# The end of a layer's attention: where the root of the variances and the first normalisation stand on ScalarE

## The chip, the cores and the metric

The kernel runs on one core of one Trainium2 chip. The metric is the device time of one execution in microseconds (us). Before the change it was 770.95 us, the median of three runs (770.76 to 773.18).

## The reference, cut to what matters

The program is two transformer layers over 16 sequences of 256 tokens of 128 numbers (4096 tokens). Each layer normalises its input and adds an attention and a mixture of eight experts to it.

```python
x = L0_attn_h
xn = _layernorm(x, axis=-1)                      # (x - mean) / sqrt(var + 1e-5)
x = x + _L0_attn_ref(xn, ...) + _L0_ffn_ref(xn, ...)   # softmax attention, 16 heads; top-2 experts
xn = _layernorm(x, axis=-1)
x = x + _L1_attn_ref(xn, ...) + _L1_ffn_ref(xn, ...)   # retention with decay, 8 heads; top-p experts
```

The change concerns the second `_layernorm`: its square root needs the variances of the sum of layer 0, and its normalised rows are the first input of layer 1. In layer 0 each head's weights are `softmax(scores / sqrt(128))`, computed with an exponential.

## The kernel before, in words

Every engine (TensorE, VectorE, ScalarE, GpSimd, which the profile calls POOL, and SyncE for transfers) has its own instruction list, written by hand, and works it off in order. Engines wait for one another on semaphores that count.

The attention of layer 0 has 64 groups of four heads of one sequence (`G0` is 64; a sequence has four groups). All engines run through the same slots, numbered 0 to 69: 64 slots for the groups and six more (`TAIL0`) in which the last groups are finished and layer 1 begins. In slot n TensorE makes the scores of group n, ScalarE takes their exponential into `probs` (line 877), POOL cuts off the masked corners (`early_cut`, `late_cut`, line 682), and TensorE weighs the values of group n-2 with them (`weigh`, lines 1683 and 1688). What comes out is copied from PSUM to `o_ring` by ScalarE in slot n+3 (`evacuate`, line 847, semaphore `o_evac`). TensorE turns that copy (`turn_out`, line 1796), VectorE divides it by the sums of the exponentials into `wv_tok` (`divide`, lines 1326 and 1328), and when a sequence's four groups are there, TensorE turns all its heads (`turn_heads`, line 1803), ScalarE copies these to `wvn` (`put_heads0`, line 859), TensorE multiplies by the output weights (line 1809) and VectorE adds the result to `x` (`add_attention`, line 1336).

The normalisation of layer 1 runs in the same slots. In slot 62 VectorE puts the variances of the first three quarters of the tokens together (`variance_of`, lines 1250 and 1252). ScalarE takes their root (`deviation1`, line 920), for which it loads another table of functions than for the exponential. VectorE then makes the reciprocal and the shift (`shift_of`, lines 1310 and 1312, in its slot 64, behind the division of group 60 and ahead of that of group 61). ScalarE normalises two tiles of the first sequence (`normalise`, line 928, into `xn_ring`), TensorE transposes them in slot 65, behind the weighing of group 63 (`transposes`, line 1757), ScalarE and VectorE split the result into two parts (`x_hl`, lines 933 and 1317), and TensorE begins the products of layer 1 (`products`, line 1763) after the last addition of layer 0.

TensorE's waits at this place are these. `turn_heads` of sequence 14 stands first in slot 64 and waits until `o_evac` counts 62 copies, that is, until group 61 is copied, and until 60 divisions are done. The weighing of group 62 behind it waits for the two heads copies in `wvn`. The weighing of group 63 waits for the copy of group 62. The order on ScalarE is set by the function `slot(g)` alone: in each slot first the copy of group n-3, then heads copies if there are any, then the exponential if there is a group n, and then the extra steps that the change moves.

Of the kernel before, what the change touches and what calls it, by code (L numbers as in the profile page):

```python
# [36 lines left out]
G0 = B * H0 // GH  # L37
# [32 lines left out]
def build(nc, a, out):  # L70
    ctx = ExitStack()
    with ctx:
# [213 lines left out]
        def num(g): return g[0] * RING + g[1]  # L286
        def div(g, by): return g[0] * (RING // by) + g[1] // by
        def plus(g, k): return g[0], g[1] + k
        def at(g, size): return g[1] % size
# [23 lines left out]
        def heads_turned(b, t):  # L313

            return 4 * b + 8 + (t if b < B - 2 else 0)
# [9 lines left out]
        def past(g, n):  # L325

            return not known(g) or num(g) >= n
# [7 lines left out]
        def within(g, total):  # L335

            return not known(g) or num(g) < total
# [460 lines left out]
        def _(act):  # L798
# [38 lines left out]
            def negate_max(g):  # L837
                act.wait_ge(mtr_done, num(g) + 1)
                if past(g, 4):
                    act.wait_ge(mrow_in[at(g, 4)], div(g, 4) * 16)  # L840
                nc.scalar.activation(m_neg[:, at(g, 4), :], ps_m, ACT.Copy, scale=-1.0).then_inc(mneg_done, 1)  # L841

            def evacuate(g):
                act.wait_ge(pv_done, num(g) + 1)
                if past(g, 2):
                    act.wait_ge(o_turned, num(g) - 1)
                nc.scalar.activation(o_ring[:, at(g, 2), :], ps_o, ACT.Copy).then_inc(o_evac, 1)

            def mark_tokens(n):

                act.wait_ge(tiles_marked, n + 1)
                some = slice(n * NT // 2, (n + 1) * NT // 2)
                nc.scalar.activation(of_tile[:, some, 0, :], in_tile[:, some, :], ACT.Copy, scale=places[:, P + 2 * NT:P + 2 * NT + 1]).then_inc(tiles_known, 1)

            def put_heads0(b, t):
                act.wait_ge(wv_mm, 2 * b + t + 1 if b < B - 2 else 2 * b + 2)
                if b >= 2:
                    act.wait_ge(wo_mm, b - 1)
                nc.scalar.activation(wvn[:, b % 2, t * P:(t + 1) * P], ps_heads(t if b >= B - 2 else 0), ACT.Copy).then_inc(wvn_done, 1)  # L859
# [4 lines left out]
            def slot(g):  # L864
                if within(plus(g, 2), G0):
                    negate_max(plus(g, 2))
                if past(g, 3) and within(plus(g, -3), G0):
                    evacuate(plus(g, -3))
                for b in range(B):
                    for t in range(TB):  # L870
                        if heads_turned(b, t) == num(g):
                            put_heads0(b, t)
                if within(g, G0):
                    act.wait_ge(st_done, num(g) + 1)
                    if past(g, 3):
                        act.wait_ge(pv_done, num(g) - 2)
                    nc.scalar.activation(probs[:, at(g, HELD), :, :], ps[:, 3:6, :], ACT.Exp, scale=float(D) ** -0.5)\  # L877
                      .then_inc(exp_done, 1)
                if 0 <= num(g) - MARK < 4:
                    mark_tokens(num(g) - MARK)  # L880
                if num(g) == G0 - 1:
                    deviation1(1, EARLY)
                if num(g) == G0:
                    act.wait_ge(rstd_ready, B + 2)
                    normalise(0, 0)
                if num(g) == G0 + 2:
                    normalise(1, 1)
                if num(g) == G0 + 3:
                    high_x(0, 0)
                if num(g) == LAST:  # L890
                    normalise(2, 0)
                    high_x(1, 1)
                if num(g) == COUNT + 1:
                    act.wait_ge(pick_d, 1)
                    nc.scalar.activation(r_s[:, 1, 0, :], r_s[:, 0, 0, :], ACT.Exp).then_inc(pick_e, 1)
# [22 lines left out]
            def deviation1(n, tiles):  # L918
                act.wait_ge(var_ready, n)
                nc.scalar.activation(std[:, tiles], var[:, tiles], ACT.Sqrt).then_inc(std_ready, 1)  # L920

            def normalise(b, u):

                if not isinstance(b, int) or b >= 7:
                    act.wait_ge(rstd_ready, B + 4)
                for t in range(TB):
                    n = b * TB + t
                    nc.scalar.activation(xn1_ring[:, u, t, :], x[:, ds(n, 1), :].rearrange("p o c -> p (o c)"), ACT.Identity,
                                         bias=shift[:, ds(n, 1)], scale=rstd[:, ds(n, 1)]).then_inc(xn_second, 1)

            def high_x(b, v):
                act.wait_ge(tr_done, B + b + 1)
                nc.scalar.activation(r32(x_hl[:, 0, ds(b * S, S)]), ps_t1(v % 2), ACT.Copy).then_inc(xh_put, 1)

            run_groups(slot, middle, TAIL0)

            def parts(b, v):
# [1146 lines left out]
```

## Time and profile before

| | before |
|---|---|
| runs | 770.95 us median of 3 (770.76 to 773.18) |
| profiled execution, its own time | 769.98 us |
| its span, first to last instruction | 768.1 us |
| mean granted TensorE clock | 0.992 |
| TensorE matmul busy | 704.7 us (92%) |
| VectorE busy | 547.3 us (71%) |
| ScalarE busy | 419.5 us (55%) |
| POOL busy | 327.5 us (43%) |

The span is what the trace shows of one execution; the execution's own time is 1.9 us longer. The page ranks engines by busy time and then follows, back from the last instruction, what released each step: that chain shows which engine sets the end. In the timeline a row is an instruction or a run of like ones, with its start in the span, its length, its engine and its line. The idle time before it and what ended that idle time stand in brackets. The names in a row are those of the program: `o_ring<-ps` is a copy from PSUM to `o_ring`. PEclk is the clock that TensorE was granted, as a share of 2.4 GHz.

### The profile page before, as it was taken

How to read it: one execution, taken by the hardware profiler on the slowest of the kernel's cores; microseconds unless marked ns; L12 is line 12 of the kernel's file. 1: busy time of each engine (PE TensorE's matmuls, PEld its weight loads, DVE VectorE, ACT ScalarE, POOL GpSimd, SP SyncE). 2: the span in 40 equal slices, each digit the busy share in tenths (PEclk: the TensorE clock that was granted, in tenths of full speed). 3: DMA queues.
4: the chain of work that ended last, by engine and by line, in shares of the span. 5: the costliest groups of instructions: out<-in, count | busy, mean ns of one | idle time of the engine just before them, and what ended most of it. 6: DMA issues, size and time to landing. Idle time of an engine off the chain costs nothing.

```text
span 768.1 us, 17690 instructions
## 1 busy us (share of the span) xinstructions
PE 704.7 (92%) x6133; PEld 526.7 (69%) x6133; DVE 547.3 (71%) x1053; ACT 419.5 (55%) x802; POOL 327.5 (43%) x433
## 2 busy tenths in 40 slices
PE   5787788998899978979898999999999999999997
PEld 4643445556755537756666888888888888888885
DVE  6878997885688856779886766666666666666665
ACT  5745665776577768667664444444444444444442
POOL 3765644783758860147694641212122222222222
PEclk9999999999999999999999999999999999999999
DMA  6974655431144420011113511112121211211100
GB/s 190 265 231 140 174 149 199 152 103 43 54 127 125 131 84 1 9 36 57 57 44 117 152 55 55 55 41 67 42 68 42 66 43 53 56 51 59 41 15 14
DMA packets 63796, 66.51 MB, mean 87 GB/s; under 512 B 6513, under 2 KB 41841, under 8 KB 63729
## 3 DMA queue, kind: packets, MB, share of 16 engines
q1 hardware_dynamic: 62128, 63.23, 27.5%
q0 software_dynamic: 1024, 2.12, 1.1%
q8 instruction: 42, 0.69, 0.4%
q10 hardware_dynamic: 576, 0.27, 0.1%
q14 instruction: 26, 0.21, 0.1%
HBM read 47.46 MB, written 17.99 MB: 85 GB/s over the span
## 4 chain that ended last, share of the span: by engine, by line
PE 75%; DVE 10%; ACT 5%; issue 4%; DMA 3%; POOL 2%; SPq 0%; ACTq 0%; POOLq 0%; DVEq 0%
PE ps L1763 25%; PE ps L1992 22%; DVE m L1241 3%; PE ps L1876 3%; PE ps L1683 3%; PE ps L1587 3%; DMA qk_parts<-qk_p 2%; PE ps L1796 2%; PE ps L1831 2%; PE ps L1597 2%; PE ps L1593 2%; PE ps L1897 1%; PE ps L1601 1%; PE ps L1688 1%; PE ps L1580 1%
## 5 line engine op out<-in xcount | busy, mean ns | idle before, releaser
L963 ACT ACTIVATE f_h<-ps 128x512 fp32r<-128x512 f32 x256 | 153.3, 599 | 197.7 <-PE ps L1763 197.7
L1463 DVE SCALAR_TENSOR_TENSOR f_l<-ps,f_h 128x512 fp32r<-128x512 f32 x256 | 175.9, 691 | 112.5 <-ACT f_h L963 111.3
L1763 PE MATMUL ps<-x_hl,w_h 128*128 (+1 forms) x512 | 200.3, 391 | 0.0
L783 POOL TENSOR_TENSOR acc<-acc,yt 128x512 f32<-128x512 f32 x55 | 70.9, 1289 | 249.8 <-DVE yt L1501 249.8
L877 ACT ACTIVATE probs<-ps 128x1536 f32<-128x1536 f32 x64 | 92.8, 1450 | 33.9 <-PE ps L1606 33.3
L1763 PEld LDWEIGHTS ps<-x_hl,w_h 128*128 128x128 f32 x512 | 96.1, 188 | 19.6
L682 POOL TENSOR_SCALAR_AFFINE_SELECT probs<-probs 128x512 f32<-128x512 f32 x128 | 78.4, 637 | 59.9 <-ACT probs L877 59.6
L1992 PE MATMUL ps<-f_l,w_h 128*128 128x512 f32 x256 | 99.8, 390 | 1.4 <-DVE f_l L1463 1.4
L1992 PE MATMUL ps<-f_h,w_h 128*128 128x512 f32 x256 | 99.7, 390 | 0.0
L1763 PE MATMUL ps<-x_hl,w_l 128*128 (+1 forms) x256 | 99.6, 389 | 0.0
L1992 PE MATMUL ps<-f_h,w_l 128*128 128x512 f32 x256 | 99.6, 389 | 0.0
L1241 DVE TENSOR_REDUCE m<-ps 128x4 f32<-128x1024 f32 x64 | 78.0, 1219 | 8.0 <-PE ps L1597 7.8
L1992 PEld LDWEIGHTS ps<-f_l,w_h 128*128 128x128 f32 x256 | 48.0, 188 | 11.8 <-DVE f_l L1463 1.8
L1992 PEld LDWEIGHTS ps<-f_h,w_l 128*128 128x128 f32 x256 | 48.1, 188 | 10.0
L1992 PEld LDWEIGHTS ps<-f_h,w_h 128*128 128x128 f32 x256 | 48.1, 188 | 10.0
L1763 PEld LDWEIGHTS ps<-x_hl,w_l 128*128 128x128 f32 x256 | 48.1, 188 | 9.6
L1234 DVE TENSOR_REDUCE m<-ps 128x4 f32<-128x512 f32 x64 | 43.5, 680 | 0.0
L1410 DVE TENSOR_TENSOR sc<-ps,upto 128x1024 f32<-128x1024 f32 x32 | 37.8, 1219 | 7.6 <-PE ps L1876 7.2
L1501 DVE SCALAR_TENSOR_TENSOR yt<-ps,b,gate_b 128x512 f32<-128x512 f32 x56 | 41.6, 743 | 1.4 <-PE ps L1992 1.4
L1683 PE MATMUL ps<-probs,v_ring 128*16 128x256 f32 x512 | 40.8, 390 | 0.8 <-ACT wvn L859 0.7
L1587 PE MATMUL ps<-mask_qk,ident_h 128*128 128x256 bf16 x128 | 25.1, 277 | 15.1 <-DVE m L1241 13.1
L841 ACT ACTIVATE m_neg<-ps 8x128 bf16<-8x128 f32 x64 | 17.0, 266 | 35.3 <-PE ps L1669 34.9
(225 smaller groups left out, 1329.5 us busy)
## 6 DMA issues: line engine op xcount, KB each, us to landing
gate_b<-gate_rows SPq DMA_DIRECT2D x64, 256.0 KB, 3.3
qk_parts<-qk_p SPq DMA_DIRECT2D x16, 512.0 KB, 3.9
k_st<-qk_parts SPq DMA_DIRECT2D x64, 96.0 KB
q_st<-qk_parts SPq DMA_DIRECT2D x64, 96.0 KB
y_tok<-zero SPq DMA_DIRECT2D x8, 512.0 KB, 2.7
w_raw<-in_w_e SPq DMA_DIRECT2D x16, 256.0 KB, 2.8
x_rows<-xn_rows SPq DMA_DIRECT2D x8, 260.0 KB, 4.2
w_up<-in_w_up SPq DMA_DIRECT2D x8, 256.0 KB, 2.9
```

What stands on the lines that cost most here:

```text
L682: nc.gpsimd.affine_select(tiles, tiles, pattern=[[0, GH], [1, P]], compare_op=ALU.is_ge, fill=0.0, base=0, channel_multiplier=-1)\
L783: nc.gpsimd.tensor_tensor(acc[:, :], acc[:, :], yt[:, e % 2, :], ALU.add).then_inc(summed, 1)
L877: nc.scalar.activation(probs[:, at(g, HELD), :, :], ps[:, 3:6, :], ACT.Exp, scale=float(D) ** -0.5)\
L963: nc.scalar.activation(r32(f_h[:, m % 4, :]), ps[:, m % 4, :], ACT.Relu).then_inc(f_hi, 1)
L1234: nc.vector.tensor_reduce(m8[:, at(g, 2), :, 0], ps[:, first, :].rearrange("p (h k) -> p h k", h=GH), AX.X, ALU.max).then_inc(early_max, 1)
L1241: nc.vector.tensor_reduce(m8[:, at(g, 2), :, 1], ps[:, first + 1:first + 3, :].rearrange("p c (h k) -> p (c h) k", h=2), AX.X, ALU.max).th ...
L1463: nc.vector.scalar_tensor_tensor(out=r32(f_l[:, m % 4, :]), in0=ps[:, m % 4, :], scalar=0.0, in1=f_h[:, m % 4, :], op0=ALU.max, op1=ALU.su ...
L1501: nc.vector.scalar_tensor_tensor(out=acc[:, :] if e == 0 else yt[:, e % 2, :], in0=ps[:, 4 + e % 2, :], scalar=b2[:, e:e + 1], in1=gate_b[ ...
L1587: nc.tensor.matmul(scores_at(g)(c).rearrange("p (h k) -> p h k", h=2)[:, :, P:S], ident_h[:, :], mask_qk[:, :].unsqueeze(1).broadcast_to([ ...
L1683: nc.tensor.matmul(ps_o[32 * h:32 * h + 2 * HD0, :], v_ring[:, u, 0, k * GH + h, :], probs[:, at(g, HELD), 1 + h // 2, h % 2 * S:(h % 2 + ...
L1763: last = nc.tensor.matmul(dst, r32(lhs[i]), r32(rhs[j]), start=(k == 0), stop=(k == 2))
L1992: last = nc.tensor.matmul(ps[:, 4 + e % 2, :], r32(w[i]), r32(fs[:, m % 4, :]), start=(c == 0 and k == 0), stop=(c == FC - 1 and k == 2))
```

## The change

Two conditions in ScalarE's `slot(g)` get another slot number. `deviation1` for the first three quarters of the tokens moves from the end of slot 63 to the end of slot 64, and the normalisation of the first sequence, with its wait for the reciprocal and the shift, from the end of slot 64 to the end of slot 65. Nothing else is changed.

```diff
                 if 0 <= num(g) - MARK < 4:
                     mark_tokens(num(g) - MARK)
-                if num(g) == G0 - 1:
+                if num(g) == G0:
                     deviation1(1, EARLY)
-                if num(g) == G0:
+                if num(g) == G0 + 1:
                     act.wait_ge(rstd_ready, B + 2)
                     normalise(0, 0)
                 if num(g) == G0 + 2:
```

ScalarE's instructions at the end of the attention, before. The row of `probs` is the exponential of group 63; the rows of `o_ring` are the copies of groups 60 (first row), 61, and 62 with 63; `wvn` are the heads of sequence 14; `std` is the root, and `xn_ring` the normalisation of the first sequence.

```order
L847 ACTIVATE o_ring<-ps 128x256 [waits o_turned,pv_done]
L877 ACTIVATE probs<-ps 128x1536 [waits pv_done,st_done]
L920 ACT_TABLE_LOAD
L920 ACTIVATE std<-var 128x24 [waits var_ready]
L847 ACTIVATE o_ring<-ps 128x256 [waits o_turned,pv_done]
L859 ACTIVATE wvn<-ps 128x128 [waits wo_mm,wv_mm] x2
L928 ACTIVATE xn_ring<-x,shift,rstd 128x128 [waits rstd_ready]
L928 ACTIVATE xn_ring<-x,shift,rstd 128x128
L847 ACTIVATE o_ring<-ps 128x256 [waits o_turned,pv_done] x2
```

The same place in the changed kernel, from the copy of group 60 to that of group 63:

```order
L847 ACTIVATE o_ring<-ps 128x256 [waits o_turned,pv_done]
L877 ACTIVATE probs<-ps 128x1536 [waits pv_done,st_done]
L847 ACTIVATE o_ring<-ps 128x256 [waits o_turned,pv_done]
L859 ACTIVATE wvn<-ps 128x128 [waits wo_mm,wv_mm] x2
L920 ACT_TABLE_LOAD
L920 ACTIVATE std<-var 128x24 [waits var_ready]
L847 ACTIVATE o_ring<-ps 128x256 [waits o_turned,pv_done]
L928 ACTIVATE xn_ring<-x,shift,rstd 128x128 [waits rstd_ready]
L928 ACTIVATE xn_ring<-x,shift,rstd 128x128
L847 ACTIVATE o_ring<-ps 128x256 [waits o_turned,pv_done]
```

The copy of group 61 and the two heads copies now stand ahead of the table load and the root, and the copy of group 62 ahead of the normalisation. The instructions of the other engines stand as before.

## Rows read from the trace of the kernel before

**Rows 1.** The page: busy times (section 1) and the chain that ended last (section 4).

```profile
PE 704.7 (92%) x6133; PEld 526.7 (69%) x6133; DVE 547.3 (71%) x1053; ACT 419.5 (55%) x802; POOL 327.5 (43%) x433
...
PE 75%; DVE 10%; ACT 5%; issue 4%; DMA 3%; POOL 2%; SPq 0%; ACTq 0%; POOLq 0%; DVEq 0%
```

**Rows 2.** Waits, 276 to 286 us: who waited for whom, total, times, longest.

```profile
PE ps L1803 <- ACT o_ring L847: 2.7, 1, 2.7
```

**Rows 3.** Timeline, 276 to 286 us: start, length, engine, line, operation, idle time before.

```profile
277.16 0.62 PE L1683 MATMUL ps<-probs,v_ring 128*16 128x256 f32 x8
277.27 1.45 ACT L877 ACTIVATE probs<-ps 128x1536 f32<-128x1536 f32 x1 [0.44 <-PE ps L1606]
277.32 1.22 POOL L682 TENSOR_SCALAR_AFFINE_SELECT probs<-probs 128x512 f32<-128x512 f32 x2
...
277.60 0.40 PE L1688 MATMUL ps<-probs,v_ring 128*16 128x128 f32 x8
...
278.13 0.23 DVE L1328 TENSOR_TENSOR wv_tok<-ps,rden 128x64 f32<-128x64 f32 x1
```

**Rows 4.** Chain of waits, 276 to 292 us: start, length, what.

```profile
278.73 1.28 ACT L920
...
280.67 0.44 PE ps L1803 x2
...
291.96 0.38 PE ps L1763
```

**Rows 5.** The same timeline, from the root on.

```profile
280.03 0.22 ACT L920 ACTIVATE std<-var 128x24 f32<-128x24 f32 x1
280.16 0.36 ACT L847 ACTIVATE o_ring<-ps 128x256 f32<-128x256 f32 x1
...
280.67 0.42 PE L1803 MATMUL ps<-ident,wv_tok 128*128 128x128 f32 x2 [2.66 <-ACT o_ring L847]
280.77 0.72 POOL L665 TENSOR_TENSOR x<-x,xn_rows 128x256 f32<-128x256 f32 x1
...
281.13 0.45 ACT L859 ACTIVATE wvn<-ps 128x128 f32<-128x128 f32 x2 [0.60 <-PE ps L1803]
...
281.72 1.05 PE L1683 MATMUL ps<-probs,v_ring 128*16 128x256 f32 x8 [0.38 <-ACT wvn L859]
281.76 0.29 DVE L1310 RECIPROCAL rstd<-std 128x24 f32<-128x24 f32 x1
282.09 0.18 DVE L1312 SCALAR_TENSOR_TENSOR shift<-moments,rstd 128x24 f32<-128x24 f32 x1
...
282.31 0.88 ACT L928 ACTIVATE xn_ring<-x,shift,rstd 128x128 f32<-128x128 f32 x2 [0.73 <-DVE shift L1312]
282.52 0.67 PE L1688 MATMUL ps<-probs,v_ring 128*16 128x128 f32 x8
...
284.91 0.44 PE L1757 MATMUL ps<-ident,xn_ring 128*128 128x128 f32 x2
```

**Rows 6.** Stretches of 2 us, TensorE: length, busy (instructions), granted clock, DMA.

```profile
278.00:280.00 2.00, 0.00 (x1) 1.00 0.04 13
280.00:282.00 2.00, 0.96 (x8) 0.79 0.03 8
282.00:284.00 2.00, 2.00 (x22) 0.50 0.00 0
284.00:286.00 2.00, 2.00 (x24) 0.85 0.02 4
298.00:300.00 2.00, 0.71 (x6) 1.00 0.00 0
342.00:344.00 2.00, 1.99 (x45) 0.65 0.49 138
344.00:346.00 2.00, 2.00 (x31) 0.50 0.00 0
```

**Rows 7.** Timeline of TensorE, 298 to 303 us: a pause at full clock.

```profile
300.07 0.44 PE L1757 MATMUL ps<-ident,xn_ring 128*128 128x128 f32 x2 [1.36 <-ACT xn_ring L928]
```

## The prediction

> **What bounds the kernel now.** I read the shares and the chain of the page first. TensorE is busy for 92% of the span and holds 75% of the chain that ended last, ScalarE 5% and VectorE 10% [rows 1]: what a ScalarE edit is worth is the time by which TensorE starts earlier, not time that ScalarE saves. Then I read the waits of the stretch from 276 to 286 us, the seam between the two layers. The one long TensorE wait for another engine there is 2.7 us, once, for ScalarE's copy into o_ring at line 847 [rows 2]. Last comes the timeline, which shows the cause [rows 3, 5]. ScalarE ends its last exponential at 278.72 (277.27 plus 1.45). Then stand a table load of 1.28 us and the root at 280.03, and only then, at 280.16, the copy of group 61. Its input had long been ready: the weighing of group 61 ended at 278.00 (277.60 plus 0.40). TensorE resumes at 280.67, 0.15 us after that copy ends, with the two turns of heads that the copy holds up. In the chain of waits the load stands at 278.73 and those turns at 280.67 [rows 4].
>
> A second effect lies behind this pause. The granted clock is 1.00 from 278 to 280 us, 0.79 from 280 to 282, 0.50 from 282 to 284 and 0.85 from 284 to 286 [rows 6], so the work behind the pause runs at the lower level, 1.2 GHz. The weighing of group 62 takes 1.47 us from 281.72 to 283.19 [rows 5]; that of group 61, at the full clock, took 0.84 us from 277.16 to 278.00 [rows 3].
>
> **The change part by part.** No instruction is added or taken away; ScalarE's load, root, one copy, two heads copies and one pair of normalisations stand in another order, and the other four engines keep their rows. No DMA issue moves. So only waits are to be worked out.
>
> First, the copy of group 61 now stands directly behind the exponential. In the rows before, it started 0.09 us ahead of the modelled end of the root in front of it (280.03 plus 0.22), so it should start between 278.63 and 278.73; I take 278.65. TensorE followed the copy's start by 0.51 us (280.67 less 280.16) [rows 5]; it should now start the heads' turns at 279.16, 1.5 us earlier. Its other wait, for the division of group 59 on VectorE, ended at 278.36 [rows 3], so nothing holds it to the old time.
>
> Second, the heads copies follow 0.46 us behind the turns, as before, at 279.62, and end at 280.07; the weighing of group 62 follows 0.59 us behind their start (281.72 less 281.13) [rows 5], at 280.21. POOL's masks for group 62 ended at 278.54 [rows 3] and don't hold it.
>
> Third, the load now stands behind the heads copies: 280.07 plus 1.28 plus 0.22 for the root gives 281.57 [rows 4, 5]. Queued behind it on ScalarE is the copy of group 62, which TensorE needs before it weighs group 63. What releases that copy depends on the clock, which the trace of before can't show for a pause half as long. At the lower level the weighing of group 62 ends 1.47 us behind its start, at 281.68, later than the root: the load is hidden behind TensorE's own work, and all that follows keeps the 1.5 us. At the full clock, with 0.84 us, it would end at 281.05, and the copy would wait for the root, until about 281.48. Then the load costs 0.4 us of what the clock gives back.
>
> Fourth, VectorE. The reciprocal of the root came at 281.76, 1.5 us behind the root's end, because TensorE's late turns held up a division that stands ahead of it; that division now comes 1.5 us earlier, ahead of the root, and the reciprocal waits on the root alone. The trace of before doesn't show this hand-over bare. The shift's hand-over the other way took 0.04 us (282.27 to 282.31), the copy's to TensorE 0.15; I take 0.08, nearer the smaller, as that row is between the same two engines. The reciprocal is then at 281.65, the shift at 281.98, the normalisation at 282.20 (0.22 us behind, as before) and ended at 283.08 [rows 5]. What waits in VectorE's queue behind it is the division of group 61, which nobody wants before 283.
>
> Fifth, the transposes of the first normalised rows, where the gain can be read off; before they began at 284.91 [rows 5]. At the lower clock they keep the 1.5 us and begin at 283.4, and the normalisation has been ready for 0.3 us. At the full clock the weighing of group 63 is done at 281.48 + 0.36 + 0.15 + 0.84 = 282.83 (copy, hand-over, weighing), and the transposes wait for the normalisation until 283.08 + 0.15 = 283.23: a gain of 1.7.
>
> From there the work is the same in the same order: TensorE, VectorE and the last heads copies up to the products at line 1763 at 291.96 [rows 4]. Of what these steps need from POOL, the last addition ended at 281.49 [rows 5], 10 us before the products. So I let the gain pass to the end. The sum is between 1.5 and 1.7 us; I take 1.6. Against the profiled execution's own 769.98 us that is 768.4; that execution lies 0.97 us below the median of 770.95, and against the median it is 769.3.
>
> **The rivals.** (a) The gain lands, and a later stretch at the lower clock goes as well. There is one from 342 to 346 us, which costs 0.35 of 2 us plus 0.50 of 2 us, 1.7 us [rows 6]. The whole second layer starts 1.6 us earlier, and what the clock does there need not stay where it was. That is 3.3 us: 767.6. For it: TensorE paused for 1.36 us ahead of 300.07 [rows 7] at a granted clock of 1.00 [rows 6], so a pause alone doesn't fix a fall. Against: the work around 342 us is not changed.
>
> (b) The same with the other sign: one such stretch more, 1.7 us, in the products from 292 us on, where TensorE is the bound. It takes all of the gain back: 771.0, no change.
>
> (c) The switch of tables costs more behind a heads copy than behind the exponential, because the engine first has to end what it has in hand. If it took twice its 1.28 us, the root would end at 282.85 and the transposes start at 284.51: a gain of 0.4, 770.5. Against it: the load started 0.01 us behind the exponential's end, and the root 0.02 us behind the load [rows 3 to 5], so none of this shows before. The Trainium skill, ScalarE: Activation LUTs, section What ACT_TABLE_LOAD costs, puts a drain of about 1.38 us beside the load; the trace before, with 1.28 for all of it, doesn't agree, and by that rule the time would be an estimated 770.6.
>
> (d) The change does nothing: TensorE's pause ends on something other than the copy. For it speaks only that releasers are inferred; the 0.15 us between the copy's end and the start speak against. 770.95.
>
> (e) Slower: the first normalisation becomes the bound. It stands behind one copy and one load more than before. The point from which it loses is a root 1.7 us later than 281.57, since then the transposes start behind 284.91. If the copies that change sides needed tables of their own, two more loads of 1.28 us would stand ahead of the root: 2.56 us late, transposes at 285.79, a loss of 0.9, 771.8. Against: the order of the changed kernel has one load there.
>
> **How the numbers follow.** The forecast has 0.62, (a) 0.17, (b) 0.11, (c) 0.03, (d) 0.04, (e) 0.03. The predicted time is 769.3. The forecast's own range, with the uncertain median, is 768.4 to 770.2; with (a) and (b) the range is 767.5 to 771.3. About 0.3% (2.3 us) is what a measurement can tell from no change, so the limits are 768.6 and 773.3. Faster is most of (a), 0.16, and the low end of the forecast, 0.10: 0.26. Slower is (e) or (b) with a second stretch, or a median as high as the slowest run before (773.18): 0.06. Same is the rest, 0.68.
>
> **What would show it right or wrong.** In the profile of the changed kernel TensorE's wait for line 847 should be near 1.1 us instead of 2.7; the heads' turns should start 0.45 us behind the exponential's end instead of 1.95; the load should stand beside the weighing of group 62; the transposes of line 1757 should start 4.7 us behind the exponential's end instead of 6.2. If the copy of group 62 is released by TensorE, the load is hidden; if it follows the root directly, the load shows. A granted clock of 1.00 right through would go with the case of 1.7. The prediction is wrong if the transposes start less than 1 us earlier, or if they do and the products from 292 us on don't.

## The result and the profile after

The changed kernel ran in 770.25 us, the median of 18 runs (767.63 to 773.16), against 773.1 us for 18 runs of the kernel before beside it (770.76 to 774.42). The ratio is 0.9966, with a 95% interval of 0.9953 to 0.9979: 2.6 us faster, between 1.6 and 3.6. A second set of ten runs gave 0.9975 (0.9957 to 0.9993). The forecast was 769.3 us against a median of 770.95, a gain of 1.6 us, at the lower end of what was measured. The time is 0.05 us above the forecast's own range (768.4 to 770.2) and inside the wider one. That it came within 1 us is in part luck: the median of three runs that it started from was 2.15 us below that of 18, and its gain was about 1 us too small; the two errors go against each other.

The page after; the first line is that of the busy times, the second the chain that ended last. They answer to [rows 1].

```profile
PE 703.9 (92%) x6133; PEld 526.3 (69%) x6133; DVE 546.6 (71%) x1053; ACT 419.5 (55%) x802; POOL 327.7 (43%) x433
...
PE 75%; DVE 9%; issue 5%; ACT 4%; DMA 3%; POOL 2%; SPq 1%; ACTq 0%; POOLq 0%; DVEq 0%
```

Nearly nothing moves in such totals: 0.8 us less of TensorE's busy time, and a point less of ScalarE and of VectorE in the chain. The span went from 768.1 to 765.3 us. The change is seen in the waits and the timeline of the seam. First the wait that answers to [rows 2], in the stretch from 276 to 286 us:

```profile
PE ps L1803 <- ACT o_ring L847: 1.1, 1, 1.1
```

Then the timeline of the changed kernel there (start, length, engine, line, operation, idle time before and its releaser), to be read against [rows 3, 5]. The last exponential ends at 279.09 in this execution (277.64 plus 1.45), 0.37 us later than in the one before; that shift was there long before the seam, so all times below are counted from that end.

```profile
277.64 1.45 ACT L877 ACTIVATE probs<-ps 128x1536 f32<-128x1536 f32 x1 [0.44 <-PE ps L1606]
...
278.99 0.38 ACT L847 ACTIVATE o_ring<-ps 128x256 f32<-128x256 f32 x1
...
279.51 0.42 PE L1803 MATMUL ps<-ident,wv_tok 128*128 128x128 f32 x2 [1.13 <-ACT o_ring L847]
...
280.43 1.28 ACT L920 ACT_TABLE_LOAD   x1
...
280.56 0.62 PE L1683 MATMUL ps<-probs,v_ring 128*16 128x256 f32 x8 [0.39 <-ACT wvn L859]
...
281.73 0.22 ACT L920 ACTIVATE std<-var 128x24 f32<-128x24 f32 x1
281.86 0.36 ACT L847 ACTIVATE o_ring<-ps 128x256 f32<-128x256 f32 x1
281.98 0.30 DVE L1310 RECIPROCAL rstd<-std 128x24 f32<-128x24 f32 x1 [1.31 <-ACT std L920]
...
282.32 0.62 PE L1683 MATMUL ps<-probs,v_ring 128*16 128x256 f32 x8 [0.55 <-issue]
...
282.54 0.88 ACT L928 ACTIVATE xn_ring<-x,shift,rstd 128x128 f32<-128x128 f32 x2 [0.32 <-DVE shift L1312]
...
283.51 0.41 PE L1757 MATMUL ps<-ident,xn_ring 128*128 128x128 f32 x2 [0.35 <-issue]
```

The pause of TensorE is 1.13 us instead of 2.66. The load stands beside the weighing of group 62. The copy of group 62 starts without an idle time in its row, right behind the root: the load shows there, and TensorE has 0.55 us of idle time ahead of the weighing of group 63. The transposes start 4.42 us behind the exponential's end; in [rows 5] it was 6.19. That is 1.77 us, and it reaches the products unchanged: the scaling of the first product on VectorE (line 1368) starts 11.34 us behind the exponential's end instead of 13.10.

The clock of the changed kernel in stretches of 2 us (length, TensorE's busy time, granted clock, DMA) answers to [rows 6]:

```profile
280.00:282.00 2.00, 1.38 (x20) 1.00 0.03 8
282.00:284.00 2.00, 1.33 (x20) 1.00 0.01 4
...
336.00:338.00 2.00, 2.00 (x36) 0.56 0.03 9
338.00:340.00 2.00, 2.00 (x20) 0.59 0.02 4
...
342.00:344.00 2.00, 2.00 (x45) 1.00 0.00 0
344.00:346.00 2.00, 1.63 (x31) 1.00 0.22 52
```

At the seam the clock stays at 2.4 GHz. In the second layer's attention it falls at 336 us instead of 342, and there the changed kernel gains another 1.4 us in the two profiled executions: the scalings of the heads on VectorE (line 1389) start 1.37 us earlier up to 342 us, 2.34 us at 348 and 2.78 from 362 on; most of that comes where the clock was low before. So the 2.8 us between the two spans are 1.76 at the seam, 1.4 behind it, less the 0.37 of the late start.

### The profile page after: what moved, and what is told of

The parts are those of the page before. It is cut to its first block, busy times and chain, and to the rows that moved or that the text cites. A ratio compares the mean times of both kernels' runs of the same rounds, so it can differ in the third digit from the quotient of the medians.

```text
span 765.3 us, 17690 instructions
## 1 busy us (share of the span) xinstructions
PE 703.9 (92%) x6133; PEld 526.3 (69%) x6133; DVE 546.6 (71%) x1053; ACT 419.5 (55%) x802; POOL 327.7 (43%) x433
## 4 chain that ended last, share of the span: by engine, by line
PE 75%; DVE 9%; issue 5%; ACT 4%; DMA 3%; POOL 2%; SPq 1%; ACTq 0%; POOLq 0%; DVEq 0%
PE ps L1763 25%; PE ps L1992 22%; PE ps L1876 3%; DVE m L1241 3%; PE ps L1683 3%; PE ps L1587 3%; PE ps L1796 2%; PE ps L1831 2%; PE ps L1593 2%; PE ps L1597 2%; PE ps L1897 1%; DMA qk_parts<-qk_p 1%; PE ps L1601 1%; PE ps L1688 1%; PE ps L1580 1%
```

## The experiments

Twelve experiments ran, on nine kernels. For the profiled execution of each, the table gives what can be counted from the end of the last exponential (its start plus 1.45): the start of the first transposes (line 1757), the start of the first product's scaling (line 1368), the end of the span, and the granted clock from 280 to 300 us. The last column is the ratio of the times to the kernel before with its interval.

| kernel | transposes | scaling | end | clock 280-300 | ratio of the times |
|---|---|---|---|---|---|
| before | 6.19 | 13.10 | 489.4 | 0.91 | 1 |
| before, second (e6) | 6.36 | 13.27 | 488.8 | 0.91 | 1.0 (0.9984 to 1.0017) |
| before, third (e9) | 6.68 | 14.57 | 490.2 | 0.74 | 0.9992 (0.9974 to 1.0009) |
| changed | 4.42 | 11.34 | 486.2 | 1.00 | 0.9966 (0.9953 to 0.9979) |
| changed, second (e10) | 4.43 | 11.34 | 486.0 | 1.00 | 0.9975 (0.9957 to 0.9993) |
| e1 root alone moved | 5.47 | 12.50 | 488.3 | 0.91 | 1.0 (0.9982 to 1.0017) |
| e2 normalisation alone moved | 6.68 | 14.66 | 490.4 | 0.74 | 1.0002 (0.9983 to 1.0021) |
| e3 before, no load | 4.81 | 12.71 | 488.3 | 0.83 | 0.9967 (0.9949 to 0.9985) |
| e4 changed, no load | 3.63 | 10.54 | 489.7 | 1.00 | 0.9963 (0.9946 to 0.998) |
| e5 before, TensorE busy | 5.60 | 12.50 | 491.2 | 1.00 | 1.0013 (0.9988 to 1.0038) |
| e11 the same, second | 5.60 | 12.81 | 488.8 | 0.91 | 1.0012 (0.9988 to 1.0035) |
| e7 before, steps filled | 6.42 | 13.34 | 488.3 | 0.91 | 0.9978 (0.9964 to 0.9991) |
| e8 changed, steps filled | 4.43 | 11.31 | 486.5 | 1.00 | 0.9935 (0.9914 to 0.9956) |
| e12 the same, second | 4.43 | 11.34 | 486.7 | 1.00 | 0.9948 (0.9932 to 0.9964) |

**e1, the root alone.** Both conditions then name the same slot, so the normalisation stands ahead of the copy of group 62.

```diff
-                if num(g) == G0 - 1:
+                if num(g) == G0:
                     deviation1(1, EARLY)
```

> Only the root moves behind the copy of group 61; the first normalisation stays ahead of the copy of group 62. The theory (TensorE waits for the copies, and each of the two moves frees one copy): TensorE's pause shrinks from 2.7 to 1.1 us as with both moves, the clock does not fall, but the copy of group 62 now waits for the normalisation and starts about 4.3 us behind the end of the last exponential instead of 2.8, so the transposes of the first rows start 5.6 to 5.7 us behind it: before 6.19, with both moves 4.42. Gain at the seam about 0.5 us of the 1.76. The rival (the root alone makes the gain, the normalisation's place is idle): transposes at 4.4, gain 1.7 us.

Its timeline, from the normalisation to the transposes:

```profile
283.53 0.88 ACT L928 ACTIVATE xn_ring<-x,shift,rstd 128x128 f32<-128x128 f32 x2 [0.59 <-DVE shift L1312]
284.32 0.36 ACT L847 ACTIVATE o_ring<-ps 128x256 f32<-128x256 f32 x1
284.78 0.63 PE L1683 MATMUL ps<-probs,v_ring 128*16 128x256 f32 x8 [2.01 <-issue]
...
285.55 0.44 PE L1757 MATMUL ps<-ident,xn_ring 128*128 128x128 f32 x2
```

The copy of group 62 follows the normalisation at 4.24 us, and TensorE, which had lost its first long pause, gets a new one of 2.01 us ahead of the weighing of group 63. The transposes come at 5.47 instead of 5.6: the theory of the copies holds, the rival (4.4) falls. The theory was wrong on the clock, which falls all the same, at 290 us, in the products. The times show no gain at all, though the seam is 0.7 us shorter; what takes that back in the runs is not shown.

**e2, the normalisation alone.**

```diff
-                if num(g) == G0:
+                if num(g) == G0 + 1:
                     act.wait_ge(rstd_ready, B + 2)
```

> Only the normalisation moves behind the copy of group 62; the root stays ahead of the copy of group 61. The theory: the pause stays at 2.7 us, the clock falls behind it as before, and the copy of group 62 is released by TensorE at the lower clock anyway; transposes at 6.0 to 6.2 us behind the exponential's end, gain 0 to 0.2 us, or 0.5 us if the clock should not fall in the profiled execution. The rival (the normalisation ahead of the copy is what costs): transposes near 5.2, gain 1 us.

The pause is the old one, and nothing is gained: 6.68, later than the 6.0 to 6.2 expected, in an execution whose clock was at 0.74 from 280 to 300 us, as in the third execution of before. The rival (5.2) falls. Neither move by itself shows a gain in the times (1.0 and 1.0002, each within 0.2%), both together give 0.9966: the first takes the pause ahead of the heads' turns, and only the second keeps it from coming back one copy later.

**e3, before without the load.** A plain copy stands in the root's place; the root is left out.

```diff
-                nc.scalar.activation(std[:, tiles], var[:, tiles], ACT.Sqrt).then_inc(std_ready, 1)
+                nc.scalar.activation(std[:, tiles], var[:, tiles], ACT.Copy if n == 1 else ACT.Sqrt).then_inc(std_ready, 1)
```

> The order of before, but the root of the first three quarters of the tokens is left out: a plain copy stands in its place, so that no table load stands there (the normalised values are wrong by that). The theory (the load of 1.28 us makes the long pause): TensorE's pause is 1.3 to 1.5 us, the clock stays at 1.00, the transposes start 4.6 us behind the exponential's end, a gain of 1.6 us of before's 6.19. The rival (the place in the queue matters, not the load): transposes later than 5.5.

```profile
281.66 0.42 PE L1803 MATMUL ps<-ident,wv_tok 128*128 128x128 f32 x2 [1.24 <-ACT o_ring L847]
...
284.53 1.05 PE L1683 MATMUL ps<-probs,v_ring 128*16 128x256 f32 x8 [0.40 <-issue]
...
285.94 0.69 PE L1757 MATMUL ps<-ident,xn_ring 128*128 128x128 f32 x2
```

The pause is 1.24 us with the old order: it was the load that made it long. The times gain as much as by the change (0.9967). The transposes come at 4.81, near the 4.6 of the theory. But the expected clock of 1.00 was wrong: the weighing of group 63 takes 1.05 us, since the clock had fallen, after a pause hardly longer than that of the changed kernel.

**e4, the changed order without the load** (the same edit in the changed kernel; the root is left out).

> The changed order, with the same plain copy in place of the root (the root is left out). It shows what the moved load still costs. The theory: the copy of group 62 is then released by TensorE at 2.4 us behind the exponential instead of by the root at 2.77, the normalisation starts at 2.7 instead of 3.45, and the transposes start at 3.7 to 3.8 instead of 4.42: the load still costs 0.6 to 0.7 us. The rival (the load is hidden behind TensorE's work in the new place): transposes at 4.3 to 4.4, nothing gained.

```profile
282.31 0.39 ACT L847 ACTIVATE o_ring<-ps 128x256 f32<-128x256 f32 x1 [0.93 <-PE ps L1688]
282.60 0.87 ACT L928 ACTIVATE xn_ring<-x,shift,rstd 128x128 f32<-128x128 f32 x2
...
283.57 0.44 PE L1757 MATMUL ps<-ident,xn_ring 128*128 128x128 f32 x2
```

Now TensorE releases the copy of group 62, and the transposes start at 3.63: in the changed kernel the load still costs 0.8 us at the seam. It is not hidden, and the rival falls. The times don't show it (0.9963 beside 0.9966): 0.8 us are 0.1%, and the interval is over 0.3% wide. The late end of its profiled execution (489.7) comes from longer stretches at the lower clock in the second layer, where the clock is 0.50 from 342 to 346 and from 368 to 374 us.

**e5 and e11, before with a busy TensorE.** In slot 64 ten matmuls of constants run ahead of the heads' turns. The two added lines move later line numbers by 2.

```diff
+                if n == G0:
+                    keep_on(0, 10)
                 for b in range(B):
                     if attention_added(b) == n:
```

> The kernel before, with ten matmuls of constants on TensorE (128 by 512, into a bank that nobody reads) at the start of slot 64, so that TensorE is busy in most of the pause that the root makes; the order of ScalarE is that of before. It separates the wait from the fall of the clock. The theory (the fall costs, but part of it is given back because the copy of group 62 then waits for the normalisation): the clock stays at 1.00 from 278 to 286 us, the weighing of group 62 takes 0.84 us instead of 1.47, the copy of group 62 follows the normalisation at about 4.4 us behind the exponential's end, and the transposes start at 5.7 instead of 6.19: a gain of 0.45 us. The rival (the gain of the change is mostly the clock): transposes at 5.0 or earlier, gain 1.2 us or more.

```profile
280.11 2.33 PE L1564 MATMUL ps<-mask_qk,ident_h 128*128 128x512 bf16 x10
...
282.84 0.42 PE L1805 MATMUL ps<-ident,wv_tok 128*128 128x128 f32 x2 [0.40 <-ACT o_ring L847]
...
284.47 0.88 ACT L928 ACTIVATE xn_ring<-x,shift,rstd 128x128 f32<-128x128 f32 x2 [0.72 <-DVE shift L1312]
285.25 0.36 ACT L847 ACTIVATE o_ring<-ps 128x256 f32<-128x256 f32 x1
```

In e5 the clock stays up, the copy of group 62 then stands behind the normalisation at 4.36, and the transposes start at 5.60: 0.6 us better than before, as the theory had it (0.45), not 1.2. So of the 1.76 us in the first pair of profiles about 0.6 hang on the clock and 1.2 on the order.

> The kernel before with ten matmuls of constants in the pause, again. Its first execution had no fall at the seam and scaled the first product at 12.50 us behind the exponential, 0.6 to 0.8 ahead of before, but its runs were no faster and lost as much clock as those of before. The theory (the fillers keep the seam's clock up, and the loss of its runs lies elsewhere): 12.5 again, no stretch between 280 and 292 us, other stretches before or after. The rival (the fillers do not keep the clock up reliably): a stretch between 280 and 292 us, and the scaling at 13 or later.

The second execution has the same seam (transposes at 5.60) but a fall at 290 us, in the products, and the scaling comes at 12.81, between the two expectations. These fillers don't keep the clock up reliably, and the runs are no faster than before. In the profile of e5 part of the answer is seen: a stretch at 0.57 from 422 to 426 us, where the other profiles have none, and an end 1.8 us later than before. Why the 18 runs of this kernel have a mean span 1.5 us longer than those of before (772.04 against 770.57) at the same lost clock (9.2 and 9.1 us, as defined below) stays open.

**e6 and e9, the kernel before again.**

> The kernel before, unchanged, to see how its runs spread and where the stretches at the lower clock lie in another execution. The theory (these stretches do not keep to one place in the program): the stretch behind the seam is there again, since the pause is; those near 342 and 370 us lie elsewhere or are one more or fewer, the runs spread over some 3 us, and a higher mean clock goes with a shorter span. The rival (they belong to the place): the same starts within 0.5 us and a spread below 1 us. Ratio 1.000.

> The kernel before a third time, for another profiled execution. So far each execution in its order had a stretch at the lower clock behind the seam's pause (281.2 to 284.6 us, 282.3 to 285.7), and runs of it lose on average 2.9 us more of granted clock than runs of the changed kernel. The theory (the pause costs more than one such stretch on average, since the lower clock sometimes lasts into the products): a stretch behind the seam again, of 3.4 us or more, and the first product of layer 1 is scaled 13.1 us or more behind the exponential's end. The rival (one stretch and no more, the rest is chance elsewhere): 13.1 to 13.3 as in the first two.

The third execution of before, its clock in stretches of 2 us from 282 us on (its exponential ended at 282.29):

```profile
284.00:286.00 2.00, 1.57 (x12) 0.50 0.03 8
286.00:288.00 2.00, 2.00 (x26) 0.50 0.00 0
288.00:290.00 2.00, 2.00 (x21) 0.50 0.02 4
290.00:292.00 2.00, 1.02 (x9) 1.00 0.00 0
292.00:294.00 2.00, 1.12 (x6) 0.85 0.00 0
294.00:296.00 2.00, 2.00 (x12) 0.50 0.00 0
```

Here the lower clock lasts twice as long as in [rows 6], and it comes back in the products, where TensorE is the bound: the scaling starts at 14.57 instead of 13.10. All four profiled executions in the old order, e7 among them, have a stretch at the lower clock behind the pause. What it costs differs by 1.5 us from one to the next, and the execution that the prediction was read from has the least. The rival of e9 (13.1 to 13.3) falls. The stretch near 342 us was there in e6 too (343 to 347 us), 64 us behind the exponential's end in both; that near 370 us was not; the spread is 4.75 us (770.8 to 775.55). So neither theory of e6 holds whole: the first stretch nearly keeps its place, the second doesn't come each time.

**e10, the changed kernel again.**

> The changed kernel again, for another profiled execution. The theory (a pause of 1.1 us does not bring the clock down): 1.00 from 278 to 300 us, the transposes 4.42 us and the first product's scaling 11.3 us behind the exponential's end, within 0.05 us of the first profile; the stretches in the second layer's attention elsewhere than at 336 and 367 us, or one more or fewer. Ratio 0.996. The rival (that it stayed up was chance): a fall between 280 and 292 us and the scaling at 12.0 or later.

The seam is the same to 0.01 us, at a clock of 1.00, and the rival falls. The same seam stands in the executions of the changed order in e8 and e12. But the stretches in the second layer, which were expected elsewhere, are at the same place again:

```profile
336.00:338.00 2.00, 1.78 (x50) 1.00 0.39 126
338.00:340.00 2.00, 2.00 (x32) 0.58 0.01 5
...
368.00:370.00 2.00, 2.00 (x48) 0.76 0.00 0
370.00:372.00 2.00, 2.00 (x20) 0.50 0.22 57
```

The exponential ends 1.89 us later than in the first execution, and the stretches begin some 2 us later, so they lie 57 and 88 us behind it in both. In the three executions of before the first one lies 64 to 66 us behind it. The scalings of the heads run as in the first execution, 1.74 us ahead of before at first and 3.16 from 362 us on, both counted from the exponential's end. Over its own first stretch the changed kernel loses nothing of its lead (1.74 us ahead of it, 1.75 behind it), while before falls back by 1.0 us over its own, from 342 to 348 us. So the 1.4 us behind the seam are no chance of one execution: the place of the fall went with the order each time. Why a fall costs less at the earlier place is not shown.

**e7, e8 and e12, the second layer's steps filled.** Six matmuls of constants ahead of each turn, into the region that the turn overwrites, in the kernel before (e7) and the changed one (e8, e12).

```diff
-                pe.wait_ge(o1_evac, b + 1)
                 if b >= 1:
                     pe.wait_ge(ret_put, b)
+                for _ in range(6):
+                    nc.tensor.matmul(ps_r1.rearrange("p (h k) -> p h k", h=2), ident_h[:, :],
+                                     mask_qk[:, :].unsqueeze(1).broadcast_to([P, 2, P]), start=True, stop=True, skip_group_check=True)
+                pe.wait_ge(o1_evac, b + 1)
```

> The kernel before, with six matmuls of constants on TensorE ahead of each turn in the second layer's attention (into the region that the turn overwrites), where TensorE waits for a copy of ScalarE in each of 16 steps. The theory: the stretches at the lower clock between 325 and 400 us go, which cost before up to 1.4 us of the end; gain 0.5 to 1.5 us, and the runs spread less. The stretch behind the seam stays. The rival (the fillers delay the chain, or the falls there cost nothing): no change or slower by up to 1 us.

> The changed kernel with the same six matmuls in each step. If the part of the change's gain that does not lie at the seam is the clock's place in the second layer (3.2 us in the profiles, 1.76 at the seam), then between this kernel and the other with the fillers only the seam's 1.4 to 1.8 us remain, and both the seam and the steps keep a clock of 1.00: about 3 us under the kernel before. If it is something that the change itself does in the second layer, the difference of the two stays near 3 us.

> The changed kernel with the six matmuls in each step of the second layer's attention, again, for a narrower interval: its first runs were at 0.9935 of before, with few runs. The theory (it has neither the seam's falls nor those of the steps): ratio 0.993 to 0.995, no stretch at the lower clock between 270 and 760 us. The rival (chance in few runs): ratio of the changed kernel alone, 0.996.

The clock in e7: the seam of before, and then the steps:

```profile
284.00:286.00 2.00, 2.00 (x22) 0.50 0.01 4
286.00:288.00 2.00, 1.23 (x12) 0.95 0.00 0
334.00:350.00 16.00, 13.54 (x284) 1.00 0.16 52
350.00:366.00 16.00, 16.00 (x320) 1.00 0.16 53
```

And in e8 the seam and all of the second layer:

```profile
270.00:300.00 30.00, 22.82 (x247) 1.00 0.18 55
300.00:420.00 120.00, 110.27 (x1719) 1.00 0.17 49
420.00:540.00 120.00, 120.00 (x534) 1.00 0.25 70
```

The fillers take the falls of the steps away, in all three executions. In the profiles this helps the kernel before (e7 ends at 488.3, the three of before at 488.8 to 490.2) and not the changed one (e8 and e12 at 486.5 and 486.7, the two of the changed kernel at 486.2 and 486.0). With the fillers the change is worth 1.8 us from the exponential to the end (488.27 less 486.45; at the seam 13.34 less 11.31 is 2.0), not the 3.2 of the first pair. So the part behind the seam is what the falls cost at their places; nothing shows that the change does anything else there. The times of the same two kernels differ by more, 3.0 us (771.5 and 768.48), so that only the seam remains is shown by one pair of executions and not by the times.

The times of e8 (768.48 us, 6 runs) and e12 (769.32 us, 9 runs) are the lowest of all, at 0.9935 and 0.9948 of before. That they beat the changed kernel is not shown: the intervals overlap, and part of the difference lies outside the span. A run's own time is 2.53 us above its span in both kernels on average, but 1.74 in e7, e8 and e12, and 1.77 in e5 and e11; why is open. By mean spans, e8 and e12 are 0.55 us shorter than the changed kernel (767.31 and 767.86), less than their runs can tell from nothing.

**All runs together.** Each run has its span and its mean granted clock. Over the 112 runs of the kernel before that stand beside the experiments (e6 and e9 among them) the mean span is 770.57 us at a mean clock of 0.9882; over the 28 of the changed kernel it is 767.86 us at 0.9910. The clock that a run lost is one less its mean clock, times its span: 9.1 and 6.9 us. A straight line through all 225 runs, with an own level for each kernel, has a slope of 0.50: a run that loses 1 us more of clock is 0.50 us longer. Of the 2.7 us between the two means, 1.1 are then lost clock (0.50 times 2.2), and 1.6 remain for the order, where e5 left 1.2. This is a fit over runs, and not shown in any one of them; within single kernels the slope is between 0.45 and 0.75.

## Why the prediction was right or wrong

- **What bounds the kernel** was right: the pause of TensorE ended on the copy of group 61, and with the copy moved it shrank to 1.13 us (1.1 was said). Rival (d) falls.
- **First and second step**: copy 0.10 us ahead of the exponential's end (0.07 said), heads' turns at 0.42 (0.44), weighing of group 62 at 1.47 (1.49).
- **Third step**: the root ended at 2.86 us (2.85), the copy of group 62 started at 2.77 (2.76 in the case of the full clock). The load is not hidden. For the copy alone its price is the 0.4 us of the step (2.37 us behind the exponential's end in e4, 2.77 here), but at the transposes e4 puts it at 0.8 us: what the step lacked is that without the load the normalisation is earlier too.
- **Fourth step**: the reciprocal at 2.89 (2.93), the normalisation from 3.45 to 4.33 (3.48 to 4.36). The hand-over, taken as 0.08 us between bounds of 0.04 and 0.15, was 0.03, just under them: the root ended at 281.95, the reciprocal started at 281.98.
- **Fifth step**: the transposes at 4.42; 4.7 was said for the lower clock, 4.51 for the full one.
- **The sum** left the clock's part too small for what the profiles show. It took 1.6 us, the middle of its two cases of the clock (1.5 and 1.7); for this pair of executions the case of the full clock was right at the seam (1.76). Shown beside it: all four profiled executions of the changed order keep 2.4 GHz from 280 to 300 us, all four of the old order with its long pause fall, and one of these pays 3.2 us at the seam (14.57 less 11.34). What a fall costs was read from one execution, the one that pays least. The times put the whole at 2.6 us with 1.6 at the edge of the interval, so they alone don't show that the sum was too small.
- **The passing on to the end** was right as far as the second layer: 1.76 us at the first product were still 1.74 at the first scaling of the heads (line 1389). From there it was wrong for the kernels as they are: the lead grows to 3.2 us, most of it where before has its first stretch at the lower clock in the steps and the changed kernel has not. With the steps filled, 2.0 us at the first product are 1.8 at the end.
- **Rivals**: (a), with a chance of 0.17, came in the profiles: a later stretch at the lower clock moved and cost less, 1.4 us in all where (a) had 1.7, and e10 shows the same. The measured 2.6 us lies between the forecast's 1.6 and the 3.3 of (a). (b) and (e) did not come, nor did (c): the load began 0.01 us behind the end of the heads copies (279.97 plus 0.45), and the root 0.02 us behind the load (280.43 plus 1.28), at 281.73. The Trainium skill, ScalarE: Activation LUTs, section What ACT_TABLE_LOAD costs, has the drain of 1.38 us beside it; in the new place too the trace disagrees.

## What to carry to other kernels

The table load between a ready copy and its waiting reader cost the reader its whole length (a pause of 2.66 us with it, 1.24 without). Its place is behind the copies that are waited for first, but not behind all of them, since the load has readers too. Behind the copy of group 62 as well, an estimate from e4 and the changed kernel has the root end at some 4.3 us (2.37 for the copy's start, then 0.39, 1.28 and 0.22) and the transposes start 1.56 us behind it, as in the changed kernel, near 5.8 instead of 4.42; that was not run. Moving the root alone moved the pause to the next copy instead of ending it. The worth of such a pause is more than the pause: what the clock does behind it belongs to the sum, and it has to be read from several executions, as one of them showed only 0.6 us of a cost that reached 2 us. Effects of 1 us are then read from the trace as differences to a fixed instruction, and from times only with the runs' clock beside them.

## What was not expected of the hardware

- The lower clock can come long after the pause, when the work is dense again: in e1 and e11 TensorE was at 1.00 through the seam and up to 290 us, busy for 2.1 of the 4 us from 286 to 290, and fell to 0.51 and 0.53 from 290 to 292 us, where it was busy all the time.
- Pauses of 1.24 us (e3) and of 2.66 (before) were both followed by a fall, one of 1.13 us (changed order, four executions) by none, but neither was the one of 1.36 us in [rows 7], behind which the clock of before stayed at 1.00 up to 342 us. The length of a single pause does not decide.
- Six matmuls of constants of 128 by 256 in each step kept the clock at 1.00 from 300 us to past 540 us in three executions of three. The unfilled kernels lost two stretches there in the first profiled execution of either order. These matmuls did not make the changed kernel's profiled executions shorter.
